# A decoder layer with a mixture of experts: the shared network moved into cross attention, padding rows written early

**Profile.** One profiled execution on the slowest core, in us unless ns is written; L12 is line 12 of the kernel. 1 busy time (PEld: TensorE's weight loads), 2 busy tenths in 40 slices (PEclk: granted clock), 3 DMA queues, 4 the chain that ended last, 5 costly groups with the idle time before them and its releaser, 6 DMA issues.

```text
span 847.6 us, 19554 instructions
## 1 busy us (share of the span) xinstructions
PE 713.8 (84%) x4625; PEld 484.0 (57%) x4626; DVE 521.6 (62%) x1723; ACT 248.3 (29%) x519; POOL 412.8 (49%) x540
## 2 busy tenths in 40 slices
PE   6946868678778778789979999999999999997585
PEld 3524545435565556635446666666666666665374
DVE  5534777668778877564226666666666666665265
ACT  1213444235454444220102222222222222222012
POOL 2300555412776777675305555555555555555200
PEclk9985888579888988699989999999999999999798
DMA  8961111000222223436428989999999999986485
GB/s 278 308 211 26 27 25 24 10 15 15 86 86 80 87 85 110 154 130 220 166 78 187 206 186 205 205 206 204 207 207 204 205 208 206 205 202 119 93 262 167
DMA packets 101813, 125.13 MB, mean 148 GB/s; under 512 B 14865, under 2 KB 80897, under 8 KB 101634
## 3 DMA queue, kind: packets, MB, share of 16 engines
q1 hardware_dynamic: 56162, 68.58, 24.5%
q0 software_dynamic: 25152, 35.14, 23.1%
q10 hardware_dynamic: 20448, 20.77, 9.4%
HBM read 71.60 MB, written 50.74 MB: 144 GB/s over the span
## 4 chain that ended last, share of the span: by engine, by line
PE 45%; POOL 15%; SPq 13%; issue 11%; DVE 9%; DMA 3%; DVEq 2%; ACT 1%; ACTq 0%; POOLq 0%
PE ps L877 16%; PE ps L896 12%; POOL rows_d L467 7%; PE ps L887 5%; POOL ltmp L105 4%; SPq L318 4%; PE ps L867 3%; POOL lrs L106 3%; SPq L364 3%; PE ps L932 3%; SPq L329 2%; SPq L365 2%; DVEq L1217 1%; PE ps L743 1%; PE ps L754 1%
## 5 line engine op out<-in xcount | busy, mean ns | idle before, releaser
L489 POOL DMA_INDIRECT acc_d<-reg_q,toks x132 | 205.1, 1554 | 165.6 <-DVE reg_q L1250 153.4
L877 PE MATMUL ps<-wring,reg_q 128*128 x528 | 181.7, 467 | 1.2 <-DVE reg_q L1220 1.2
L896 PE MATMUL ps<-wring,reg_q 88*128 x528 | 136.6, 380 | 0.6 <-ACT reg_q L607 0.6
L896 PEld LDWEIGHTS ps<-wring,reg_q 88*128 88x128 f32 x528 | 99.4, 191 | 38.0 <-issue 7.8
L467 POOL DMA_INDIRECT rows_d<-x_sb,slot x96 | 93.7, 976 | 38.0 <-issue 25.0
L877 PEld LDWEIGHTS ps<-wring,reg_q 128*128 128x128 f32 x528 | 91.6, 194 | 30.2 <-issue 2.9
L1220 DVE COPY reg_q<-ps 128x256 f32<-128x256 f32 x132 | 56.0, 425 | 62.8 <-PE ps L867 60.1
L607 ACT ACTIVATE reg_q<-ps 88x256 f32<-88x256 f32 x132 | 50.2, 380 | 151.6 <-PE ps L887 103.1
L1250 DVE TENSOR_SCALAR reg_q<-ps,wcol 128x256 f32<-128x256 f32 x132 | 63.8, 483 | 30.9 <-PE ps L896 29.7
L611 ACT ACTIVATE reg_q<-ps 128x176 f32<-128x176 f32 x132 | 41.9, 318 | 123.6 <-PE ps L877 123.6
L1230 DVE TENSOR_TENSOR reg_q<-reg_q,ps 128x176 f32<-128x176 f32 x132 | 44.6, 338 | 41.9 <-ACT reg_q L611 41.5
(11 more groups left out here) (182 smaller groups left out, 1092.6 us busy)
## 6 DMA issues: line engine op xcount, KB each, us to landing
wring<-in_wgu SPq DMA_DIRECT2D x64, 352.0 KB
reg_q<-rows_d ACTq DMA_DIRECT2D x134, 136.0 KB
wring<-in_wdn SPq DMA_DIRECT2D x64, 176.0 KB
acc_d<-pad SPq DMA_DIRECT2D x68, 128.0 KB
wring<-acc_d SPq DMA_DIRECT2D x16, 512.0 KB, 4.6
rows_d<-pad SPq DMA_DIRECT2D x33, 136.0 KB
rows_d<-pad POOLq DMA_DIRECT2D x32, 136.0 KB, 2.1
acc_d<-reg_q,toks POOLq DMA_INDIRECT x132, 4.7
```

Source lines behind the costliest of these rows:

```text
L489: g.indirect_dma_start(out=acc_d[:, :], out_offset=bass.IndirectOffsetOnAxis(ap=toks[:, q:q + 1], axis=0), in_=y_sb[:, q, :], in_offset=No ...
L877: last = mm(ps[:, 2 + r, 0:2 * F], xgT[:, r, c * P:(c + 1) * P], wring[:, bass.ds(w_slot * W_SLOT + c * 2 * F, 2 * F)], start=(c == 0), st ...
L896: last = mm(ps[:, 6 + r, 0:D], actT[0:FH, r, c * P:(c + 1) * P], wring[0:FH, bass.ds(slots[0] * W_SLOT + WGU + c * D, D)], start=(c == 0), ...
```

**Old kernel.**

| what | value |
|---|---|
| median of 3 runs | 850.04 us (847.9 to 854.09) |
| the profiled execution, its own time | 849.2 us |
| its span in the trace | 847.6 us |
| TensorE, VectorE, GpSimd busy | 713.8, 521.6, 412.8 us |
| ScalarE busy | 248.3 us |
| granted TensorE clock, mean over the span | 0.908 of full speed |

**Computes.**

```python
x = _layernorm(x + attn(x, Wq, bq, Wk, bk, Wv, bv, Wo, bo, alibi_slopes))   # 16 heads of 16, causal
x = _layernorm(x + xattn(x, ctx, ctx))                                      # 32 heads of 8, 8 key heads
# the mixture of experts, on x of 2048 x 256
scores = softmax(x @ gate_w.T)                                              # 64 experts
topk_w, topk_ids = top_k(scores, 6);  topk_w /= sum(topk_w) + EPS
gu = einsum('th,efh->tef', x, w_gate_up);  g, u = gu[..., :176], gu[..., 176:]
routed = einsum('tef,ehf->th', silu(g) * u * comb[:, :, None], w_down)
sg, su = split(x @ ws_gate_up.T, 352)
shared = (silu(sg) * su) @ ws_down.T
x = _layernorm(x + routed + shared)
```

**Modification.** The first three of the four groups of the shared network run inside the steps of cross attention, one part a step (three parts gate and up, one part down), in the second pair of score banks; the fourth runs after the last tile. The steps of cross attention are reordered on all engines: TensorE now makes the scores of pair 0 two tiles ahead, and a tile's logits, experts and ranks come in one step, two steps after its attention. The first 128 rows of every expert's region are filled with padding by four transfers on ScalarE's queue during self attention, ahead of the scatters, and the stores behind the region's fill are gone; instead the last block of an expert with more than 128 rows is moved back so that it ends at the fill, and rows that it has in common with the block before it are masked by a second small table. The middle groups of the expert stage that are always there (22 of them) are written out instead of looped. The diff is cut to its core; the reordering on VectorE and ScalarE, which moves lines without changing them, is left out.

```diff
         def groups(eng, last, step):
 
             sure = T * TOPK // P // XS - 1
-            assert sure % 2 == 1
-            with eng.Fori(0, sure // 2) as pair:
-                for h in range(2):
-                    step(pair * 2 + (1 + h))
+            for n in range(1, sure):
+                step(n)
             with eng.Fori(sure, NB // XS - 1) as n:
                 with eng.If_lt(eng.to_reg(n), last):
                     step(n)
+
+        def shared_at(i):
+
+            n, f = divmod(i - GROUP - 2, GROUP)
+            return (n, f) if 0 <= n < GM else (-1, -1)
 
...
-            sp.wait_ge(tb_off, 1)
-            with sp.Fori(0, NE // 2) as e:
-                at_row = sp.value_load(offi[0:1, bass.ds(e, 1)], min_val=0, max_val=PAD_ROW)
-                sp.dma_start(rows_d[bass.ds(at_row, P), :], pad[:]).then_inc(pads, 16)
 
...
+                    if j == 0:
+                        pool.wait_ge(pads, 16 * N_PADS)
...
-            pool.wait_ge(tb_off, 1)
-            with pool.Fori(NE // 2, NE) as e:
-                at_row = pool.value_load(offi[0:1, bass.ds(e, 1)], min_val=0, max_val=PAD_ROW)
-                pool.dma_start(rows_d[bass.ds(at_row, P), :], pad[:]).then_inc(pool_pads, 16)
-
-
-            pool.wait_ge(pads, 16 * N_PADS)
 
...
 
-            tiles(sc, self_step, 1, 1)
+            pad_at = rows_d[0:NE * REGION, :].rearrange("(e r) d -> r e d", r=REGION)[0:P]
+
+            def pad_rows(part):
+                e = slice(part * (NE // 4), (part + 1) * (NE // 4))
+                sc.dma_start(pad_at[:, e, :], pad[:].unsqueeze(1).to_broadcast([P, NE // 4, ROW])).then_inc(pads, 16)
+
+            sc.wait_ge(dinit, 3)
+            for i in range(-1, NT + 1):
+                self_step(i, i % 2)
+                if i in (1, 4, 7, 10):
+                    pad_rows(i // 3)
...
+                n, f = shared_at(i)
+                if 0 <= f < 3:
+                    m = SFC[f][1]
+                    sc.wait_ge(sg_mm, n * 3 + (f + 1))
+                    wait(sc, sh_in, n * 3 + f)
+                    a.activation(sgate_m[0:m, :], ps[0:m, 2, :], ACT.Silu).then_inc(sg_act, 1)
...
+                if c == 1:
+                    n, f = shared_at(i - 1)
+                    if 0 <= f < 3:
+                        pe.wait_ge(sh_in, n * 3 + f + 1)
+                    elif f == 3:
+                        pe.wait_ge(sd_ev, n * 2 + 2)
...
-            def shared_up(n, f):
+            def shared_up(n, f, bank):
 
                 f0, m = SFC[f]
-                wait(pe, sh_in, n * 3 + (f - 2))
                 for u in range(2):
                     for k in range(KC):
-                        last = mm(ps[0:m, SBANK[f] + u, :], wsgu_sb[:, k, u * SF + f0:u * SF + f0 + m],
-                                  x2T[:, k, bass.ds(n * N512, N512)], start=(k == 0), stop=(k == KC - 1))
+                        last = mm(ps[0:m, bank + u, :], wsgu_sb[:, k, u * SF + f0:u * SF + f0 + m],
+                                  x2T[:, k, n * N512:(n + 1) * N512], start=(k == 0), stop=(k == KC - 1))
                 last.then_inc(sg_mm, 1)
 
+            def shared_down(n, u, bank, hidden):
+
+                for j in range(2 * u, 2 * u + 2):
+                    for f in range(3):
+                        m = SFC[f][1]
+                        last = mm(ps[:, bank, (j % 2) * D:(j % 2 + 1) * D], hidden[0:m, f, j * P:(j + 1) * P], wsd_sb[0:m, f, :],
+                                  start=(f == 0), stop=(f == 2))
+                last.then_inc(sd_mm, 1)
+
+            def shared_part(i):
+                n, f = shared_at(i)
+                if n < 0:
+                    return
+                pe.wait_ge(xs_sub, min((i + 1) * KC, KC * NT))
+                if f < 3:
+                    pe.wait_ge(x2T_in, (n + 1) * GROUP)
+                    wait(pe, sh_in, n * 3 + f)
+                    wait(pe, sd_ev, n * 2)
+                    shared_up(n, f, 2)
+                else:
+                    pe.wait_ge(sh_in, n * 3 + 3)
+                    for u in range(2):
+                        shared_down(n, u, 2 + u, shid_m)
+
             def cross_step(i, r):
+                shared_part(i)
+                if there(i, -2):
+                    j = i - 2
+                    pe.wait_ge(x2_done, j + 1)
+                    if there(i, -3):
+                        pe.wait_ge(rk_free, j)
+                    else:
+                        pe.wait_ge(x1_ev, i + 2)
+                    for c in range(KC):
+                        last = pe.transpose(xT_ps[:, c * P:(c + 1) * P], x_sb[:, j, c * P:(c + 1) * P], ident[:])
+                    last.then_inc(x2_t, 1)
+                if there(i):
+                    turn(i, r, 0)
+                if there(i, -2):
+                    j = i - 2
+                    pe.wait_ge(x2T_in, j + 1)
+                    for c in range(KC):
+                        last = mm(lg_ps, x2T[:, c, j * P:(j + 1) * P], gw_sb[:, c, :], start=(c == 0), stop=(c == KC - 1))
+                    last.then_inc(lg_mm, 1)
                 if there(i, 1):
-                    scores(i + 1, 1 - r, 0)
+                    scores(i + 1, 1 - r, 1)
...
                 if there(i):
-                    turn(i, r, 0)
+                    turn(i, r, 1)
+                if there(i, 2):
+                    scores(i + 2, r, 0)
+                if i == NT + 1:
+                    shared_up(GM, 0, SBANK[0])
                 if there(i, -2):
...
-            def shared_down(n, r):
-                pe.wait_ge(sh_in, n * 3 + 3)
-                for j in range(GROUP):
-                    wait(pe, sd_ev, n * GROUP + (j - 1))
-                    for f in range(3):
-                        m = SFC[f][1]
-                        last = mm(ps[:, 4 + j % 2, 0:D], shid[0:m, r, f, j * P:(j + 1) * P], wsd_sb[0:m, f, :],
-                                  start=(f == 0), stop=(f == 2))
-                    last.then_inc(sd_mm, 1)
-
-            def shared_step(n, r, more=True):
-                if more:
-                    shared_up(n + 1, 0)
-                shared_down(n, r)
-                if more:
-                    shared_up(n + 1, 1)
-                    shared_up(n + 1, 2)
-
-            shared_up(0, 2)
-            shared_step(0, 0)
-            shared_step(1, 1)
+            pe.wait_ge(sd_ev, GM * 2)
+            for f in range(1, 3):
+                shared_up(GM, f, SBANK[f])
+            pe.wait_ge(sh_in, GM * 3 + 3)
+            shared_down(GM, 0, 4, shid[:, 1, :, :])
             pe.wait_ge(tb_cols, 1)
-            pe.wait_ge(sd_ev, 2 * GROUP)
-            pe.transpose(ps[0:8, 4, 0:P], cols[:, 0:8], ident[:]).then_inc(tb_t, 1)
+            pe.transpose(ps[0:10, 0, 0:P], cols[:, 0:10], ident[:]).then_inc(tb_t, 1)
+            shared_down(GM, 1, 5, shid[:, 1, :, :])
             pe.wait_ge(tb_row, 2)
-            shared_step(2, 0)
-            shared_step(3, 1, more=False)
-            pe.wait_ge(sd_ev, NT)
+            pe.wait_ge(sd_ev, NT // 2)
...
+            def shared_product(n, f):
+                m = SFC[f][1]
+                wait(ve, sd_mm, n * 2)
+                ve.wait_ge(sg_act, n * 3 + (f + 1))
+                v.tensor_tensor(shid_m[0:m, f, :], sgate_m[0:m, :], ps[0:m, 3, :], ALU.mult).then_inc(sh_in, 1)
+
+            def shared_rows(n, u, bank):
+                first = n * GROUP + 2 * u
+                ve.wait_ge(sd_mm, n * 2 + (u + 1))
+                v.tensor_tensor(share[:, first:first + 2, :], ps[:, bank, :].rearrange("p (i d) -> p i d", i=2),
+                                x_sb[:, first:first + 2, 0:D], ALU.add).then_inc(sd_ev, 1)
+
...
+                n, f = shared_at(i)
+                if 0 <= f < 3:
+                    shared_product(n, f)
+                elif f == 3:
+                    for u in range(2):
+                        shared_rows(n, u, 2 + u)
...
+                t.then(v.tensor_scalar(cape[:], nblk, float(P), 0.0, ALU.subtract, ALU.max))
+                t.then(v.scalar_tensor_tensor(cape[:], cape[:], float(-PAD_ROW), eo[:], ALU.add, ALU.add))
...
+                t.then(v.tensor_tensor(ge_end, inb, cape[:], ALU.mult))
+                t.then(v.tensor_reduce(capc[:, c:c + 1], ge_end, AX, ALU.add))
...
+                t.then(v.tensor_tensor(capc[:, c:c + 1], capc[:, c:c + 1], cols[:, 2 + c:3 + c], ALU.min))
+                t.then(v.tensor_tensor(cols[:, 8 + c:9 + c], cols[:, 2 + c:3 + c], capc[:, c:c + 1], ALU.subtract))
+                t.then(v.tensor_scalar(cols[:, 2 + c:3 + c], capc[:, c:c + 1], float(PAD_ROW), None, ALU.add))
...
             table_counts()
-            shared_product(0, 0)
+            last_product(0)
             end = pre[table_prefix()]
-            shared_product(0, 1)
+            last_product(1)
             table_ends(end)
-            shared_product(0, 2)
             table_column(end, 0)
-            shared_step(0)
+            last_product(2)
             table_column(end, 1)
-            shared_step(1)
+            shared_rows(GM, 0, 4)
```

(198 more changed lines are left out.)

37 lines of the change are left out of this document (5 added, 32 removed).

**Forecast.** Between cross attention and the first expert block a queue, not arithmetic, was taken to bind. Sum: 850 - 33 (that stretch) + 12 (cross attention) - 3 (groups written out) + 1 (padding) = 827 us, range 811 to 844.

**Outcome.** New time over old: 0.9751, so faster.

The changed kernel takes 829.64 us (median, 827.35 to 831.42) where the kernel before took 850.37 us beside it: a ratio of 0.9751, 95% interval 0.9707 to 0.9796. The profiled execution's span is 828.6 us, 19.0 us under that of before. The chain that ended last is now 62% TensorE and 2% GpSimd.

What follows compares the result with a forecast made beforehand.

Steps and rivals of the forecast that it cites:

- the stretch from the end of routing: Between cross attention and the first expert block: padding leaves the path, the vector chain of the tables remains; 33 us less.
- Cross attention: 49 us of shared-network matmuls come in, TensorE becomes the limit in place of GpSimd: 190 us, 12 us more.
- the padding in self attention: In self attention: writing 8.9 MB of padding there costs about 1 us.
- Writing out the groups: In the expert stage: groups written out should save about 3 us, an estimate.
- the slower case that was feared: Score-bank round trip adds 3 us to each of 12 steps and padding delays query loads: about 870 us; slower 0.05.
- the other half: In self attention: the padding delays the query loads by some 10 us.

**Why the prediction was right, and which of its terms were not.**

The forecast was 827 us and the kernel takes 829.6. The main cause of the gain is the one named: the stretch from the end of routing, when the fill of every expert's region is known, to the first expert block. It fell from 64.1 to 28.1 us, 36.0 us where 33 were forecast. What is left in it is VectorE's work on the tables, 18.2 us, and the tables' way through DRAM to the first block, 9.9 us.

But the argument for it was half of the truth. It said that the queue of padding stores bound this stretch and that the shared network hid under it. In fact two jobs of the same length ran side by side. With the padding early and the shared network put back behind cross attention, the stretch took 63.9 us (TensorE busy for 59.6 of it) and the kernel 860.7 us. With the shared network inside cross attention and the padding stores put back, it took 64.6 us and the kernel 858.2 us. Both are slower than the 851.6 us of the kernel before beside them: each half of the change alone has a price (about 10 us of self attention for the early padding, 4 us of cross attention for the shared network) and frees nothing, and only both together free the stretch. The forecast came out because the change does both. The trace of the kernel before could have told it: TensorE was busy 56.7 of the 64.1 us, and its last matmuls of the shared network (L836) ended 0.8 us ahead of the first transpose (L867; in brackets the idle time ahead of a line and what ended it).

```profile
426.67 5.46 PE L836 MATMUL ps<-wsd_sb,reg_v 128*128 128x256 f32 x24 [1.47 <-DVE reg_v L1181]
432.91 0.44 PE L867 MATMUL ps<-ident,reg_q 128*128 128x128 f32 x2 [0.78 <-DMA reg_q<-rows_d]
```

Cross attention was forecast 12 us longer, as 49 us of matmuls would make TensorE its limit in place of GpSimd. TensorE did become the limit: it is busy 180.0 of 199.5 us, and the chain of waits runs through it. But the stage grew by 6.2 us. The moved matmuls took what was forecast, about 51 us. The sum was too large because it added them to the stage's own matmuls as these ran before: they took 141.0 us at a granted clock of 0.84 over the stage, and 125.1 us at 0.95 with the shared network among them. In otherwise the same order of steps the stage took 191.3 us without the shared network and 196.6 to 199.5 us with it (one trace and four), so the moved work costs 5 to 8 us, and the new order may give 2 us back.

The term that failed is the padding in self attention: 8.9 MB of it were to cost about 1 us, for which the forecast gave no reason. It measured 10.3 us: self attention took 121.0 us where it had taken 110.7. The DMA engines had room on the mean (a share of 0.10 in this stage before); but the padding comes in four bursts of 2.2 MB that fill the 16 DMA engines for 8 to 10 us each. Beside a burst one query load of the chain of waits took 6.48 us to land in place of 1.79 us, and SyncE needed 0.9 to 1.6 us to issue one in place of 0.59. SyncE issues the 128 query loads of this stage one behind the other nearly without a pause, and they took 10.2 us longer to issue, 97.8 in place of 87.6 us. With the bursts moved behind the last query loads self attention took 111.8 us, and with the padding stores back behind the fill 111.1 us. The Trainium skill says in "DMA: Bandwidth & Descriptors", section "Issuing engines are not separate DMA queues", that transfers started by the scalar, sync or gpsimd engine run on the same 16 DMA engines and interleave. The trace agrees: beside ScalarE's padding that load of SyncE's took more than three times as long to land.

Writing out the groups was to save 3 us; it saved nothing that the traces show. From first to last accumulating scatter the expert stage took 350.9 us before, 351.3 written out, and 351.5 with the loop put back alone. TensorE was busy 342.3 of these 350.9 us with the loop and 341.8 of 351.3 without it, so the loop did not hold it up.

So the terms were off by 9 us (padding) and 4 (the expert blocks) in one direction and by 6 (cross attention) and 3 (the stretch to the first block) in the other, and the errors cancelled: that the forecast came within 3 us is luck in part, that the kernel is faster is not. Of the slower case that was feared, the score banks' way from the shared network to the scores and back was to add 3 us in each of 12 steps, which did not come true, as the stage grew by 6.2 us in all; the other half, query loads delayed by some 10 us, did, almost to the number.

**What to carry to other kernels.**

When a queue holds the chain of waits, look how far the next job beside it has come at the moment the chain ends: here TensorE finished within 2 us of it, and removing either job alone gained nothing. Put bulk transfers that can run early where no small load is waited for; judge that by what the stretch waits for, not by its mean DMA share. Whether smaller transfers would have done as well was not tried. Work moved into a stage where TensorE has gaps can cost far less than its own length: here 51 us of matmuls cost 5 to 8 us, and the granted clock was 0.85 without them and 0.95 to 0.98 with them.

**What was not expected of the hardware.**

The time of the first expert blocks varies with what TensorE did just before them. From the first transpose to the first accumulating scatter issued takes 12.5 us in the changed kernel at a granted clock of 0.57 (the mean of the two levels in the trace, 0.5 and 1.0), after a stretch in which TensorE was busy 15.0 of 28.1 us and idle in the last 6.0 of them. With the shared network put back behind cross attention, TensorE was busy 59.6 of the 63.9 us ahead, the clock was 1.00, and the same work took 8.0 us, of which TensorE was busy 6.2 in place of 10.4. Against a TensorE that stays busy the 28.1 us stretch thus has a price of 4.5 us behind it. Against the kernel before it is only 0.6 us: there TensorE was busy 56.7 of the 64.1 us ahead, the last idle piece 0.8 us, and the same work still took 11.9 us at a clock of 0.71. Why the clock fell there and not with the shared network put back, where TensorE stopped for 0.8 to 1.1 us at a time as well, stays open.

SyncE's time to issue a load is not constant. It is 0.59 us for most of the 128 query loads. While a padding transfer of another queue fills the DMA engines, four or five in a row take 0.9 to 1.6 us: 20 loads of the 128 took over 0.85 us with the four bursts, 5 in the kernel before, where they stand singly.
